# Attention denominators of a graph kernel moved from VectorE to TensorE and ScalarE, queries and keys laid out head by head

## The edit

The decay and update of `c.den` leave DVE. ACT now reads the old denominators at the group's address, scaled by `decay`, into a tile `faded` (`fade`), PE adds that tile to `p_den` with one more matmul against the identity, and ACT copies the sum back to `c.den` (`keep`). `p_add` moves from the two banks of `p_den` into that of `p_back`, with one buffer in place of two. The columns of Wq, bq, Wk and bk are permuted on the host so that the 16 elements of a head lie side by side in queries and keys, and the score reduce reads them in that order; values keep their layout.

```diff
--- before.py
+++ after.py
@@ -534,17 +534,19 @@
         factor = s.sb("factor", [R, 3, S])
         p_pick = s.ps("p_pick", [P, S, P])
         p_score = s.ps("p_score", [P, P])
-        p_back = s.ps("p_back", [P, P + S])
+        p_given = s.ps("p_back", [P, P + S + 3 * G])
+        p_back = p_given[:, 0:P + S]
         p_prob, p_alpha = p_back[:, 0:P].rearrange("p (s r) -> p s r", s=S), p_back[:, P:P + S]
         p_sum = [s.ps(f"p_sum{b}", [P, S, P]) for b in two]
-        p_more = [s.ps(f"p_den{b}", [P, P + 3 * G]) for b in two]
-        p_den = [p_more[b][:, 0:P] for b in two]
+        p_den = [s.ps(f"p_den{b}", [P, P]) for b in two]
         p_ends = p_score[0:R, 0:2 * S].rearrange("p (s k) -> p s k", s=S)
         p_factor = p_pick[:].rearrange("p s e -> p (s e)")[:, 0:3 * S].rearrange("p (i s) -> p i s", i=3)
         p_own = p_pick[:].rearrange("p s e -> p (s e)")[:, 4 * S:4 * S + 3]
         if dots:
             p_exp = s.ps("p_exp", [P, S, D])
             prod = s.sb("prod", [P, S, D])
+            faded = s.sb("faded", [P, P])
+            faded_ready, denned, ordered = s.sem("faded_ready"), s.sem("denned"), s.sem("ordered")
             score = [s.sb(f"score{b}", [P, S, R]) for b in two]
             back = [s.sb(f"back{b}", [P, P + S]) for b in two]
             prob = [back[b][:, 0:P].rearrange("p (s r) -> p s r", s=S) for b in two]
@@ -554,7 +556,7 @@
             alpha = [s.sb(f"alpha{b}", [P, S]) for b in ring]
             score = s.sb("score", [P, P])
         if scatter:
-            p_add = [p_more[b][:, P:].rearrange("p (t k) -> p t k", t=G) for b in two]
+            p_add = p_given[:, P + S:].rearrange("p (t k) -> p t k", t=G)
             key_row = [s.sb(f"key_row{b}", [P, GE]) for b in ring]
             earlier = s.sb("earlier", [P, GE])
             same = [s.sb(f"same{t}", [P, (t + 1) * P], BF16) for t in range(G)]
@@ -576,6 +578,7 @@
              "copied", "probs", "messages", "summed", "done"))
         joined, asked, given, chained, fetched = (s.sem(n) for n in ("joined", "asked", "given", "chained", "fetched"))
         EARLY = 8
+        DONE = S if dots else 2 * S
         STARTS = 3 + (2 if dots else 0) + (2 if scatter else 0)
         pattern = "p t (d h) -> p t d h" if dots else "p t (h d) -> p t h d"
         block = s.block()
@@ -673,12 +676,12 @@
                 if dots:
                     if at_least(turn, b, 2):
                         wait(summed, turn, b, -1)
-                        wait(done, turn, b, -3 * S, 2 * S)
-                    nc.scalar.copy(back[b % 2][:], p_back[:]).then_inc(copied, 1)
+                        wait(done, turn, b, -DONE, DONE)
+                    nc.scalar.copy(back[b % 2][:], p_back).then_inc(copied, 1)
                     return
                 if at_least(turn, b, RING):
                     wait(summed, turn, b, 1 - RING)
-                    wait(done, turn, b, (1 - RING) * 2 * S, 2 * S)
+                    wait(done, turn, b, (1 - RING) * DONE, DONE)
                 nc.scalar.copy(alpha[b][:], p_alpha).then_inc(copied, 1)
                 for t in streams:
                     last = nc.scalar.activation(prob[b][:, t, :], p_prob[:, t, :], ACT.Identity,
@@ -696,10 +699,38 @@
 
                 wait(risen, turn, b)
                 if at_least(turn, b, RING):
-                    wait(done, turn, b, (1 - RING) * 2 * S, 2 * S)
+                    wait(done, turn, b, (1 - RING) * DONE, DONE)
                 nc.scalar.activation(decay[b][:], step_up[:], ACT.Exp, scale=-1.0).then_inc(decayed, 1)
                 wait(decayed, turn, b)
                 nc.scalar.activation(decay_s[:], c.of_stream[:], ACT.Identity, scale=decay[b][:]).then_inc(masked, 1)
+
+            kept_at, faded_at = [], []
+
+            def find_kept(turn, b):
+                kept_at[:] = read_bases(act, c.stream_bases, kept_regs, turn * RING + b)
+
+            def find_faded(turn, b):
+                faded_at[:] = read_bases(act, c.stream_bases, faded_regs, turn * RING + b)
+
+            def fade(turn, b):
+
+                if at_least(turn, b, 1):
+                    wait(denned, turn, b, 0, S)
+                wait(decayed, turn, b)
+                act.sem_inc(ordered, 1)
+                for t in streams:
+                    own = slice(t * R, (t + 1) * R)
+                    nc.scalar.activation(faded[own, :], c.den[own, bass.ds(faded_at[t], P)], ACT.Identity,
+                                         scale=decay[b][own, :]).then_inc(faded_ready, 1)
+
+            def keep(turn, b):
+
+                wait(summed, turn, b)
+                act.sem_inc(ordered, 1)
+                for t in streams:
+                    own = slice(t * R, (t + 1) * R)
+                    nc.scalar.activation(c.den[own, bass.ds(kept_at[t], P)], p_den[b % 2][own, :],
+                                         ACT.Identity).then_inc(denned, 1)
 
             def exponentials(turn, b):
                 wait(lowered, turn, b)
@@ -713,7 +744,11 @@
                     wait(topped, turn, b, -1)
                 nc.scalar.copy(gaps[b % 2][:], brk[:, bass.ds((turn * RING + b) * P, P + 1)]).then_inc(gapped, 1)
 
-            order = [(0, given_back), (2, gap), (2, across), (3, one_hots), (3, one_hots_end),
+            kept_regs, faded_regs = ([act.alloc_register(f"{name}_{k}{t}") for t in streams] if dots else []
+                                     for k in ("kept", "faded"))
+            order = [(-1, find_kept if dots else None), (0, find_faded if dots else None),
+                     (-1, keep if dots else None), (0, fade if dots else None),
+                     (0, given_back), (2, gap), (2, across), (3, one_hots), (3, one_hots_end),
                      (2, None if dots else fetch), (1, decays), (1, exponentials)]
 
             def slot(turn, b):
@@ -723,7 +758,7 @@
 
             for part in two:
                 act.wait_ge(brk_in[part], S * 16)
-            pipeline(act, slot, 3)
+            pipeline(act, slot, 3, 1 if dots else 0)
             act.wait_ge(asked, 1)
             nc.scalar.activation(factor[:], ref[:], ACT.Exp).then_inc(given, 1)
 
@@ -756,7 +791,7 @@
 
             def total_weight(turn, b):
                 wait(added, turn, b)
-                nc.vector.tensor_reduce(c.add[:, bass.ds((turn * RING + b) * G, G)], p_add[b % 2], AX,
+                nc.vector.tensor_reduce(c.add[:, bass.ds((turn * RING + b) * G, G)], p_add, AX,
                                         ALU.add).then_inc(sums, 1)
 
             def product(turn, b):
@@ -766,7 +801,7 @@
 
             def scores(turn, b):
                 wait(multiplied, turn, b)
-                nc.vector.tensor_reduce(score[b % 2][:, :, 0:H], prod[:].rearrange("p t (d h) -> p t h d", h=H), AX,
+                nc.vector.tensor_reduce(score[b % 2][:, :, 0:H], prod[:].rearrange("p t (h d) -> p t h d", h=H), AX,
                                         ALU.add).then_inc(scored, 1)
 
             def leak(turn, b):
@@ -836,15 +871,13 @@
                 wait(copied, turn, b)
                 wait(summed, turn, b)
                 kept = back[b % 2][:, P:P + S] if dots else alpha[b][:]
-                if scatter and inside(*later(turn, b, 2)):
-                    wait(added, *later(turn, b, 2))
                 if at_least(turn, b, 1):
-                    wait(done, turn, b, 0, 2 * S)
+                    wait(done, turn, b, 0, DONE)
                 for t in streams:
                     at = c.acc[:, t, bass.ds(bases[t], P)]
                     nc.vector.scalar_tensor_tensor(at, at, kept[:, t:t + 1], p_sum[b % 2][:, t, :], ALU.mult,
                                                    ALU.add).then_inc(done, 1)
-                for t in streams:
+                for t in streams if not dots else ():
                     own = slice(t * R, (t + 1) * R)
                     at = c.den[own, bass.ds(bases[t], P)]
                     nc.vector.scalar_tensor_tensor(at, at, decay[b][own, :], p_den[b % 2][own, :], ALU.mult,
@@ -912,7 +945,9 @@
             chain(nc.vector.tensor_tensor(ref[:], ref[:], c.unlike[:], ALU.mult))
             dve.sem_inc(asked, 1)
             dve.wait_ge(joined, 2)
-            dve.wait_ge(done, NG * 2 * S)
+            dve.wait_ge(done, NG * DONE)
+            if dots:
+                dve.wait_ge(denned, NG * S)
             dve.reg_load(base_regs, c.stream_bases[0:1, 0:S])
             borders = [dve.snap(r, min_val=0, max_val=NC - 1) for r in base_regs]
             for i in range(3):
@@ -970,11 +1005,14 @@
             def add_weights(turn, b):
 
                 wait(same_ready, turn, b, G, G)
+                if at_least(turn, b, 1):
+                    wait(sums, turn, b, 0)
                 if at_least(turn, b, 2):
-                    wait(sums, turn, b, -1)
+                    wait(copied, turn, b, -1)
+                    wait(messages, turn, b, -1)
                 for t in range(G):
                     for u in range(t, G):
```

(22 more changed lines are left out.)

## What the kernel has to compute

```python
h = X @ W_in + b_in
q = (h @ Wq + bq).reshape(N, DH, NH) * DH ** (-0.5)
k = (h @ Wk + bk).reshape(N, DH, NH)
v = (h @ Wv + bv).reshape(N, DH, NH)
score = jnp.einsum('edh,edh->eh', q[rows], k[cols])
m = jax.ops.segment_max(score, rows, num_segments=N)
p = jnp.exp(score - m[rows])
denom = jax.ops.segment_sum(p, rows, num_segments=N)
attn = p / denom[rows]
out = jax.ops.segment_sum(attn[:, None, :] * v[cols], rows, num_segments=N)
```

## Where the time went without the edit

| what | before |
|---|---|
| median of 3 runs | 3942.52 us (3941.44 to 3942.9) |
| profiled execution: its time, its span | 3941.83 us, 3940.1 us |
| busy over the span: PE, DVE, ACT, POOL | 79%, 51%, 29%, 43% |
| within 600 to 800 us (attention): PE, DVE, ACT, POOL | 150.70, 185.89, 76.44, 148.96 us of 200 |
| within 600 to 800 us: granted PE clock, DMA share | 0.66, 0.41 |

### Profiler output for the unedited kernel

How to read it: one execution, slowest core, us unless ns; L and a number is a source line. 1 busy time by engine, 2 the same in 40 slices (tenths; PEclk the granted TensorE clock), 3 DMA queues, 4 the chain that set the end, 5 groups by cost and what they waited for, 6 DMA issues and landing times. The chain is left out here.

```text
span 3940.1 us, 65834 instructions
## 1 busy us (share of the span) xinstructions
PE 3114.5 (79%) x17457; PEld 2168.0 (55%) x17457; DVE 2016.6 (51%) x6194; ACT 1127.8 (29%) x3700; POOL 1705.5 (43%) x1688
## 2 busy tenths in 40 slices
PE   2177777777758799999999999945777774899987
PEld 1066666666654355555555555524555553888886
DVE  3299999999960000000000000046999985777775
ACT  1043333333320000000000000026888853333332
POOL 1277777777757200000000000016777750777774
PEclk9566666666669899999999999977877777899998
DMA  8944444444308785575567556614333321555453
GB/s 317 303 123 117 117 117 117 117 117 117 112 6 295 220 300 201 208 283 191 202 222 268 191 202 236 250 39 93 75 76 76 76 48 61 149 137 138 137 137 92
DMA packets 279463, 619.26 MB, mean 157 GB/s; under 512 B 111661, under 2 KB 196195, under 8 KB 251024
## 3 DMA queue, kind: packets, MB, share of 16 engines
q1 hardware_dynamic: 198336, 445.31, 33.2%
q0 software_dynamic: 80480, 166.61, 15.8%
q10 hardware_dynamic: 576, 6.55, 0.4%
HBM read 557.59 MB, written 60.70 MB: 157 GB/s over the span
## 5 line engine op out<-in xcount | busy, mean ns | idle before, releaser
L1321 PE MATMUL prop_p_h<-prop_ring,all_acc 128*128 128x448 f32 (+1 forms) x2520 | 952.9, 538 | 4.3 <-DMA prop_ring<-scratch_A 4.3
L1321 PEld LDWEIGHTS prop_p_h<-prop_ring,all_acc 128*128 128x128 f32 x2520 | 475.7, 190 | 462.6 <-issue 456.4
L1370 DVE SCALAR_TENSOR_TENSOR all_acc<-prop_p_h,all_acc 128x448 f32<-128x448 f32 (+1 forms) x70 | 43.5, 622 | 1167.6 <-PE prop_p_h L1321 1162.7
L250 POOL MEMSET all_acc<- 128x13312 f32 (+1 forms) x3 | 28.0, 9342 | 1325.9 <-POOLq L66 1325.9
L1534 PE MATMUL tp_p_sum<-tp_pick,tp_msg 128*128 128x128 f32 x4160 | 492.1, 278 | 70.9 <-DVE tp_msg L1489 70.8
L632 POOL DMA_INDIRECT attn_gat<-scratch_kv_rows,all_index x416 | 416.9, 1002 | 255.6 <-issue 221.9
L1534 PEld LDWEIGHTS tp_p_sum<-tp_pick,tp_msg 128*128 128x128 f32 x4160 | 474.5, 193 | 88.9 <-issue 75.2
L632 POOL DMA_INDIRECT gat_gat<-scratch_xw_rows,all_index x416 | 410.8, 987 | 189.9 <-issue 127.7
L1438 POOL DMA_INDIRECT tp_gat<-scratch_tp_rows,all_index x416 | 420.9, 1012 | 166.2 <-issue 104.5
L500 POOL DMA_INDIRECT scratch_A<-matrix_add,matrix_to x416 | 408.0, 981 | 173.0 <-issue 122.8
L1400 ACT COPY all_acc<-prop_p_t 128x512 f32<-128x512 f32 (+1 forms) x70 | 37.8, 540 | 1345.8 <-PE prop_p_t L1297 1345.8
(11 more groups left out here) (255 smaller groups left out, 4840.3 us busy)
## 6 DMA issues: line engine op xcount, KB each, us to landing
prop_ring<-scratch_A SPq DMA_DIRECT2D x180, 1600.0 KB, 7.9
scratch_A<-start_zeros SPq DMA_DIRECT2D x21, 1600.0 KB
attn_win<-scratch_q_rows SPq DMA_DIRECT2D x416, 64.0 KB
attn_key_row<-scratch_key SPq DMA_DIRECT2D x104, 256.0 KB
prop_kept<-scratch_A SPq DMA_DIRECT2D x8, 1600.0 KB
attn_gat<-scratch_kv_rows,all_index POOLq DMA_INDIRECT x416
scratch_A<-matrix_add,matrix_to POOLq DMA_INDIRECT x416
gat_gat<-scratch_xw_rows,all_index POOLq DMA_INDIRECT x416
```

The source lines that it names most:

```text
L1321: last = nc.tensor.matmul(p_chunk[n], h[:, k, :], rows[:, a:z], start=k == 0, stop=ends)
L1370: nc.vector.scalar_tensor_tensor(ht[:, a:z], p_chunk[n], 1.0 - ALPHA, x01[:, a:z], ALU.mult, ALU.add).then_inc(evacuated, 1)
```

## Measured

Change in run time: +3.8%.

The changed kernel takes 4092.86 us (median of 4 runs, 4091.4 to 4095.32) against 3942.71 us for the kernel before in the same session: ratio 1.0378, 95% interval 1.036 to 1.0396. It is 150 us slower.

What follows compares the result with a forecast made beforehand. The prediction took the loop of DVE and ACT's exponential-to-copy stretch as the limit: 2.34 us longer less 1.47, some 0.6 to 0.9 us per group, 62 to 90 us in all, giving 4005 us, range 3900 to 4085.

Steps and rivals of the forecast that it cites:

- PE's extra matmul: On PE, adding the faded tile: goes into PE's own waits and adds no wait to the loop.
- The loop as the limit: In each group of 512 edges, DVE and ACT's stretch from exponential to copy set the pace together, 104 times.
- The gain: On DVE inside the loop, the four denominator updates are removed: 1.47 us less per group.
- The price of the eight instructions: On ACT between a group's exponential and copy, eight instructions of 128 columns: 2.4 us, with the wait between the halves.
- The address reads: On ACT ahead of the eight instructions, two sets of addresses read: 0.55 us for both, beyond the exponential of 0.29 us.
- The discount: In the loop's sum, 2.34 us longer less 1.47 was written as 0.6 to 0.9 us per group, 62 to 90 us.
- The way to the faster side: Address reads hide, eight instructions cost 0.2 us each, GpSimd's queue then binds: about 40 us at most, 3905 us; faster 0.27.

## Review

### Why the direction was right and the size too small

**The main cause.** The change puts two address reads and eight ACT instructions (four copies of the denominators back to their accumulator, four scaled reads of the old ones) ahead of ACT's copy of the probabilities, which the next DVE message waits for. ACT works in order, so in a group read from the timeline the stretch from exponential to copy grew from 0.90 to 4.10 us, while DVE's part of the same loop shrank by only 1.58 us. Shown by moving the reads and those instructions behind that copy and the two copies after it: the same work, PE's extra matmul and the single accumulator of edge weights included, then takes 3890.02 us in place of 4092.86, less than the 3939.37 us of the kernel before the change.

**The loop as the limit: right.** I forecast that DVE's stretch and ACT's from exponential to copy set the pace together, and that a shorter score reduce would count only if DVE came last there. With the score reduce in order as the only change to the kernel before, DVE lost 0.386 us per group and the time stayed at 3939.11 us, ratio 0.9997. The reduce runs beside ACT's stretch; the denominator updates stood ahead of it, so their 1.47 us did come off the loop.

**The gain: right.** I took off 1.47 us for the denominator updates; the group in the timeline shows 1.58 us, the average 1.63.

**The price of the eight instructions: the step that failed.** I took 2.4 us from four similar ones on 128 partitions that came in 1.28 us. Measured: 1.15 us for the four copies back, 0.21 us of wait, 1.67 us for the four scaled reads, 3.05 us from first start to ACT's copy. The copies back last 0.27 us each and come 0.29 us apart, the pace that I had assumed. The scaled reads last 0.40 us each and come 0.42 us apart, where the four that I went by, just as long, came 0.29 us apart. So the 0.65 us that I missed per group, 68 us in all, lie in the scaled reads and in the wait.

The Trainium skill (ScalarE: Activation LUTs, What ACT_TABLE_LOAD costs) puts an ACTIVATE at 186 ns + 0.833 ns per element, 93 ns more for each per-partition operand, and lets neighbours overlap by about 93 ns. By that a scaled read lasts 386 ns, an estimate; the trace has 398 ns and agrees. The trace does not bear out the overlap for these eight: 1.67 us for four leaves none, and there the measurement decides.

**The address reads: mis-sized too.** I took 0.55 us for both reads beyond the exponential, from 0.27 us that DVE stood idle behind a message for one read. The group in the timeline has 0.75 us idle, 0.2 us more, and the average of 63 groups is 0.91 us. With the eight instructions at a fixed address and no reads (the denominators are then wrong), the kernel took 3983.05 us, and the first copy back started 0.85 us earlier after the exponential. That is still 44 us more than the kernel before: the eight instructions alone cost more than DVE saved.

**The discount: without a row.** My own terms gave 2.34 - 1.47 = 0.87 us per group, 90 us; I then wrote 0.6 to 0.9 and put the time at the low end, 62 us, though nothing in the profile paid for that. With the two missed terms (0.65 + 0.21) the sum is 1.73 us, less the 0.11 us that DVE saved beyond my figure: 1.62 us, as the group in the timeline shows. On average it was 1.53 us: the group that I read in the kernel before was a quick one (0.90 us from exponential to copy, 1.09 on average; 8.81 us in all, 8.92 on average), and the address reads, dearer on average than in the group shown, make up a part of that. The time of 4092.86 us fell just outside the range of 3900 to 4085.

**The way to the faster side: the right bound, the wrong condition.** I said that GpSimd's queue allows some 40 us and 3905 us, to be had if the address reads hid and each of the eight instructions cost 0.2 us. The kernel with the instructions moved came near it: 8.53 us per group, with GpSimd's queue full, 40 us off this stage, 3890.02 us in all. It did not need hidden reads or cheaper instructions, only their place behind the copies.

**PE's extra matmul: right.** I put it at nothing. With it and its wait left out (the denominators are then wrong) the kernel took 4084.97 us in one run, 7.9 us less of 150, and a group took 10.44 us against 10.45.

### What to carry to other kernels

An engine with idle time is not free at every place of its queue. Before work is moved to it, find the instruction of that queue that another engine waits for last, and put the new work behind it. And a busy share such as DVE's 93% in the kernel before does not show that an engine is the limit: look for what ended its last wait in each round, even if the wait is short, because a shorter instruction ahead of it may only make it longer.

### What the runs showed of the hardware

- Reducing 512 f32 values to 32 took DVE 1072 ns with the summed elements 32 bytes apart and 686 ns with them side by side. The Trainium skill (SBUF — State Buffer, Door 1) speaks of 16-byte lines in SBUF, and says that each access that goes on to a new line pays; this case's two times agree with that.
- Four ACT instructions on 32 partitions each (128 columns, `scale` from SBUF) took 1.67 us and did not overlap, with register addresses and with fixed ones alike. Four copies from PSUM on 32 partitions each, without such an operand and 0.27 us each, took 1.15 us and did not overlap either. Four on 128 partitions with `bias` from SBUF, 0.40 us each, took 1.28 us, which is 0.29 us apart. What makes the difference, the partitions or something else, was not separated.
- Two reads of four addresses into ACT's registers, with nothing but an exponential of 0.29 us to run beside them, held the engine's next instruction back by 0.85 us (1.05 us after the exponential's start with the reads and a register address in that next instruction, 0.20 us without both).
